# Expert records in one region per expert, and only filled tiles processed from a list that runs across images

**Profile.** The page is one execution under the profiler, slowest core; times in us unless marked ns, Lnnn a source line. Parts: engine busy times, 40 slices in busy tenths (PEclk is TensorE's granted clock), DMA queues, the critical chain, the costliest instruction groups (busy, mean ns, idle before and its releaser), DMA issues.

```text
span 4215.6 us, 76041 instructions
## 1 busy us (share of the span) xinstructions
PE 3799.3 (90%) x26064; PEld 2264.8 (54%) x26064; DVE 3471.4 (82%) x5742; ACT 2924.2 (69%) x5922; POOL 1314.0 (31%) x1068
## 2 busy tenths in 40 slices
PE   7998989899898998989899898999989899898974
PEld 2655646465464655646465464645646465464653
DVE  7878879788897979879788897979879788897972
ACT  5858768586775858768586775858678586776842
POOL 1123305142241523305142241523305142241426
PEclk9999999999999999999999999999999999999986
DMA  5000203021030301203021030200203021030001
GB/s 98 12 19 25 49 8 67 18 55 29 10 59 16 61 23 27 50 9 61 15 49 26 7 54 14 55 20 20 44 9 55 14 44 26 5 51 14 19 22 30
DMA packets 174775, 136.04 MB, mean 32 GB/s; under 512 B 78463, under 2 KB 153675, under 8 KB 174408
## 3 DMA queue, kind: packets, MB, share of 16 engines
q0 software_dynamic: 43728, 76.65, 10.3%
q1 hardware_dynamic: 129990, 53.55, 5.1%
q10 hardware_dynamic: 690, 0.98, 0.1%
HBM read 89.84 MB, written 60.40 MB: 36 GB/s over the span
## 4 chain that ended last, share of the span: by engine, by line
PE 59%; DVE 23%; ACT 10%; issue 7%; POOL 1%; DMA 0%; SPq 0%; DVEq 0%; POOLq 0%; ACTq 0%
PE ps L764 18%; PE ps L736 16%; DVE att L1472 6%; PE ps L613 5%; PE ps L627 4%; PE ps L713 4%; DVE att L1470 4%; PE ps L701 3%; PE ps L642 3%; ACT att L1044 2%; PE ps L793 2%; DVE flat L1204 2%; ACT att L1041 2%; ACT th L936 2%; DVE st L1169 1%
## 5 line engine op out<-in xcount | busy, mean ns | idle before, releaser
L1472 DVE TENSOR_TENSOR att<-att 128x785 f16<-128x785 f32 x1600 | 1552.6, 977 | 160.6 <-ACT att L1044 104.0
L1044 ACT ACTIVATE att<-ps 128x785 f32<-128x785 f32 x1600 | 1329.5, 832 | 170.7 <-PE ps L736 125.6
L764 PE MATMUL ps<-att,v 128*128 128x393 f16 (+1 forms) x6400 | 1347.9, 333 | 63.4 <-ACT ctxT L1033 31.8
L736 PE MATMUL ps<-kA 128*128 128x393 f16 (+1 forms) x3200 | 1059.5, 331 | 34.8 <-ACT att L1044 19.3
L736 PE MATMUL ps<-kB,kA 128*128 128x393 f16 (+1 forms) x3200 | 1058.9, 331 | 0.0
L575 POOL DMA_INDIRECT out_dram<-fo,fidx x560 | 678.0, 1211 | 1094.5 <-DVE fo L1518 845.2
L764 PEld LDWEIGHTS ps<-att,v 128*128 128x128 f16 x6400 | 605.9, 98 | 576.3 <-DVE att L1472 83.4
L563 POOL DMA_INDIRECT expert_records<-rec,slot x400 | 486.2, 1216 | 1225.4 <-DVE slot L1375 1108.4
L1470 DVE CAST att<-att 128x785 f16<-128x785 f32 x1008 | 591.0, 586 | 94.7 <-ACT att L1044 52.9
L1041 ACT ACTIVATE att<-ps 128x785 f16<-128x785 f32 x592 | 494.3, 835 | 153.6 <-PE ps L736 144.3
L936 ACT ACTIVATE th<-ps,b2c 128x784 f32<-128x784 f32 x320 | 286.9, 913 | 284.9 <-PE ps L628 159.6
(11 more groups left out here) (193 smaller groups left out, 3598.9 us busy)
## 6 DMA issues: line engine op xcount, KB each, us to landing
frec<-expert_records SPq DMA_DIRECT2D x70, 528.0 KB
xpa<-in_x_dram POOLq DMA_DIRECT2D x30, 784.0 KB, 12.1
xpb<-in_x_dram POOLq DMA_DIRECT2D x30, 784.0 KB, 19.8
out_dram<-rec SPq DMA_DIRECT2D x16, 768.0 KB
out_dram<-fo,fidx POOLq DMA_INDIRECT x560
expert_records<-rec,slot POOLq DMA_INDIRECT x400
expert_records<-fillrec POOLq DMA_DIRECT2D x1, 2112.0 KB, 14.0
att<-in_L_ffn_w_dram SPq DMA_DIRECT2D x2, 512.0 KB
```

What stands on the lines that cost most here:

```text
L736: last = nc.tensor.matmul(dst, kA[:, P * m:P * m + P], keys[:, u * UQ + off:u * UQ + off + n], start=keys is kA, stop=keys is kB)
L764: last = nc.tensor.matmul(dst, v3[:, m, 0:2 * D], part[:, k % HR, off:off + n], start=m == 0 and part is eh, stop=m == NT - 1 and part is el)
L1044: nc.scalar.activation(e32[:, g % ER, :], pair(2 * (g % 2)), ACT.Exp, scale=float(D) ** -0.5, accum_out=rs[:, m, u:u + 1]).then_inc(s_exp, 1)
L1472: nc.vector.tensor_tensor(el[:, g % HR, :], e32[:, g % ER, :], eh[:, g % HR, :], ALU.subtract).then_inc(s_el, 1)
```

**Old kernel.**

| what the page says | value |
|---|---|
| time, median of three | 4215.96 us |
| the profiled execution: its time, its span | 4217.4 us, 4215.6 us |
| busy: TensorE matmuls (PE) | 3799.3 us, 90% |
| busy: VectorE (DVE) | 3471.4 us, 82% |
| busy: ScalarE (ACT) | 2924.2 us, 69% |
| busy: GpSimd (POOL) | 1314.0 us, 31% |
| chain that ended last: PE, DVE, ACT, issue | 59%, 23%, 10%, 7% |
| loads of expert records | 70 of 528.0 KB |
| first fill of the records | one of 2112.0 KB, 14.0 us to land |

**Reference program.**

```python
h = token_stage(x)                       # 3x3 unfold, gate, W1, W2, W3
h = concatenate([cls_tok, h], axis=1)    # B, 3137, 64
h = h + attention(layernorm(h))          # softmax(x x^T / 8) x
# experts, on layernorm(h), T = B * 3137 rows
idx = argmax(softmax(x @ gate_w + gate_b)); prb = probs[idx]
pos = position of the row among the rows of its expert, over all images
kept = pos < C                           # C = ceil(1.25 * T / E)
hmid = relu(buf[e] @ w1[e] + b1[e])      # 64 -> 256
y = (hmid @ w2[e] + b2[e]) * prb * kept  # 256 -> 64, then nan_to_num
h = h + y
```

**Modification.** Each expert gets a fixed region of 7936 rows for all images, all filled with an empty record at the start (eight fills and one more of 128 rows in place of one of 4096 rows). A row's place is its expert's region and the count so far. Only tiles that are full become entries of a list (row of the tile, expert), held in a table of 56 places; 24 entries are taken in an attention (three groups), and the rest waits for the next one. Part-filled tiles are processed only after the last image, where the list is worked off in seven groups. Attention 0 has no group, attention 1 has two. A group is loaded by eight transfers from rows read at run time. The steps of the groups in an attention are set anew, the expert work of a step goes ahead of its V products, the vector pieces that make the list replace those of the old table, and the check for old records is dropped from the finish. The diff, cut to its core:

```diff
-    FT = (N + E * (P - 1)) // P
     GT = 8
-    HT = 2 * GT
-    assert FT == 2 * HT
-    LT = 3 * HT
-    FINISH = 9
+    MAIN = 3
+    KEEP = MAIN * GT
+    W_TAB = 56
+    LAST = W_TAB // GT
+    REGION = -(-CAP // P) * P
+    FILL = E * REGION
+    def groups(i):
+        if i < 2:
+            return (1, 2) if i else ()
+        return tuple(range(MAIN if i < B else LAST))
+    def groups_ahead(i):
+        return sum(len(groups(k)) for k in range(i))
+    def number(i, q):
+        return groups_ahead(i) + groups(i).index(q)
+    FINISH = 8
     RLAG = 2
-    TURN_STEPS = (17, 35, 53, 71)
-    HIDDEN_STEPS = tuple(range(s + 2, s + 2 + 2 * GT, 2) for s in TURN_STEPS)
-    FINISH_STEPS = tuple(range(s + 19, s + 19 + FINISH) for s in TURN_STEPS)
+    TURN_STEPS = (14, 49, 72)
+    HIDDEN_STEPS = (tuple(range(16, 48, 4)), (51, 54, 56, 59, 61, 64, 66, 69), tuple(range(74, 90, 2)))
+    FINISH_STEPS = (tuple(range(47, 47 + FINISH)), tuple(range(73, 73 + FINISH)), tuple(range(91, 91 + FINISH)))
...
-    recs = nc.dram_tensor("expert_records", (FT * P, REC), F32, kind="Internal").ap()
+    recs = nc.dram_tensor("expert_records", (FILL + P, REC), F32, kind="Internal").ap()
...
+            for e in range(E):
+                sp.dma_start(recs[REGION * e:REGION * (e + 1), :].rearrange("(p r) c -> p r c", p=P),
+                             fillrec[:, :].unsqueeze(1).broadcast_to([P, REGION // P, REC])).then_inc(s_fill, 16)
+            sp.dma_start(recs[FILL:FILL + P, :], fillrec[:, :]).then_inc(s_fill, 16)
...
-            def load_pair(first, half):
-                for r in range(2):
-                    sp.wait_ge(f_o, first + (r + 1))
-                    g = 2 * half + r
-                    sp.dma_start(frec[:, r, :, :],
-                                 recs[P * GT * g:P * GT * (g + 1), :].rearrange("(g p) c -> p g c", p=P)
-                                 ).then_inc(f_ld[r], 16)
...
+            def load_group(i, q):
+                n = number(i, q)
+                if q:
+                    sp.wait_ge(s_row, i)
+                    sp.wait_ge(s_scat, i * (16 * NT))
+                if n >= 2:
+                    sp.wait_ge(f_o, n - 1)
+                at = GT * q if q else KEEP
+                rows = nc.values_load_multi_w_load_instructions(
+                    rowt[0:1, at:at + GT], engines=[sp.engine], min_val=0, max_val=FILL,
+                    skip_runtime_bounds_check_because="made on the chip from counts held to the capacity")[1]
+                for t in range(GT):
+                    sp.dma_start(frec[:, n % 2, t, :], recs[bass.ds(rows[t], P), :]).then_inc(f_ld[n % 2], 16)
+            for b in range(B):
+                if b:
+                    load_group(b, 1)
+                    load_group(b, 2)
+                    load_group(b + 1, 0)
                 write_rows(b)
-            sp.wait_ge(s_scat, (B - 1) * (16 * NT))
-            load_pair((B - 1) * 4 + 2, 0)
-            load_pair((B - 1) * 4 + 4, 1)
-            write_rows(B - 1)
-            sp.wait_ge(s_scat, B * (16 * NT))
-            load_pair(B * 4 + 2, 0)
-            load_pair(B * 4 + 4, 1)
+            for q in range(1, LAST):
+                load_group(B, q)
...
             def scatter_image(b):
-                for r in range(2):
-                    pool.wait_ge(f_ld[r], b * 32 + 48)
+                if not b:
+                    pool.wait_ge(s_fill, 16 * (E + 1))
...
-            for b in range(0, B - 1):
-                next_image(b)
+                for q in groups(i):
+                    scatter_group(i, q)
+            for b in range(B):
+                if b < B - 1:
+                    next_image(b)
+                if b:
+                    scatter_image(b - 1)
                 scatter_results(b)
                 record_low(b)
-                scatter_image(b)
-            scatter_results(B - 1)
-            record_low(B - 1)
             scatter_image(B - 1)
             scatter_results(B)
...
+                    for q in groups(b):
+                        if g - RLAG in HIDDEN_STEPS[q]:
+                            t = HIDDEN_STEPS[q].index(g - RLAG)
+                            result(b, q, t, experts[t])
+                        if g == TURN_STEPS[q]:
+                            experts = turn_records(b, q)
+                        if g in HIDDEN_STEPS[q]:
+                            t = HIDDEN_STEPS[q].index(g)
+                            hidden(b, q, t, experts[t])
...
                         last.then_inc(s_pv, 1)
-                    for q in range(4):
-                        if g - RLAG in HIDDEN_STEPS[q]:
-                            t = HIDDEN_STEPS[q].index(g - RLAG)
-                            result(b, q // 2, q % 2, t, experts[t])
-                        if g == TURN_STEPS[q]:
-                            experts = turn_records(b, q // 2, q % 2)
-                        if g in HIDDEN_STEPS[q]:
-                            t = HIDDEN_STEPS[q].index(g)
-                            hidden(b, q // 2, q % 2, t, experts[t])
...
-            for p in range(1, 3):
-                for r in range(2):
-                    last_group(p, r)
+            for q in range(1, LAST):
+                last_group(q)
...
+                whole = 0.5 / P - 0.5 + (0.0 if b < B - 1 else (P - 1) / P)
                 link(nc.vector.tensor_copy(n, pre[:, :, NT]))
-                link(nc.vector.tensor_scalar(tiles, n, 1.0 / P, (P - 1) / P - 0.5 + 0.5 / P, ALU.mult, ALU.add))
-                link(nc.vector.tensor_copy(emi[:, :], tiles))
-                link(nc.vector.tensor_copy(tiles, emi[:, :]))
+                link(nc.vector.tensor_tensor(total, seen[:, :], n, ALU.add))
+                link(nc.vector.tensor_scalar(filled, total, float(CAP), 1.0 / P, ALU.min, ALU.mult))
+                link(nc.vector.tensor_scalar(filled, filled, whole, None, ALU.add))
+                link(nc.vector.tensor_copy(emi[:, :], filled))
+                link(nc.vector.tensor_copy(filled, emi[:, :]))
             def place_ends(b):
...
+                link(nc.vector.tensor_tensor(starts, filled, full[:, :], ALU.subtract))
+                link(nc.vector.tensor_tensor_scan(ends, ones, starts, 0.0, ALU.mult, ALU.add))
+                link(nc.vector.tensor_tensor(starts, ends, starts, ALU.subtract))
+                link(nc.vector.tensor_scalar(lo, length, float(-KEEP), float(GT), ALU.add, ALU.max))
+                link(nc.vector.tensor_tensor(length, lo, ends[:, E - 1:E], ALU.add))
...
+            def place_base(b):
+                link = placec.link
+                link(nc.vector.tensor_tensor(rowb, full[:, :], starts, ALU.subtract))
+                link(nc.vector.tensor_scalar(rowb, rowb, float(P), None, ALU.mult))
+                link(nc.vector.tensor_tensor(rowb, rowb, erowf[:, :], ALU.add))
+                link(nc.vector.tensor_copy(full[:, :], filled))
+                link(nc.vector.tensor_tensor(kpos[:, :], tpos[:, :], lo.broadcast_to([P, W_TAB]), ALU.subtract))
+            def place_from(b):
+                placec.link(nc.vector.tensor_tensor(ehot[:, :, :], over(kpos[:, :], E), each(starts), ALU.is_ge))
+            def place_upto(b):
+                link = placec.link
+                link(nc.vector.tensor_tensor(eprod[:, :, :], over(kpos[:, :], E), each(ends), ALU.is_ge))
+                link(nc.vector.tensor_tensor(ehot[:, :, :], ehot[:, :, :], eprod[:, :, :], ALU.subtract))
...
             def place_experts(b):
                 link = placec.link
-                link(nc.vector.tensor_tensor(ehot[:, :, :], tileno[:, :, :],
-                                             ends.unsqueeze(1).broadcast_to([P, FT, E]), ALU.is_ge))
-                link(nc.vector.tensor_reduce(ejf[:, :], ehot[:, :, :], AX_X, ALU.add))
+                link(nc.vector.tensor_tensor(eprod[:, :, :], ehot[:, :, :], each(eidx[:, :]), ALU.mult))
+                link(nc.vector.tensor_reduce(app[:, 0, :], eprod[:, :, :], AX_X, ALU.add))
+            def place_firsts(b):
+                link = placec.link
+                link(nc.vector.tensor_scalar(kpos[:, :], kpos[:, :], float(P), None, ALU.mult))
+                link(nc.vector.tensor_tensor(eprod[:, :, :], over(kpos[:, :], E), each(rowb), ALU.add))
+            def place_starts(b):
+                link = placec.link
+                link(nc.vector.tensor_tensor(eprod[:, :, :], eprod[:, :, :], ehot[:, :, :], ALU.mult))
+                link(nc.vector.tensor_reduce(app[:, 1, :], eprod[:, :, :], AX_X, ALU.add))
+            def place_merge(b):
+                link = placec.link
+                old, new = tab[:, (b + 1) % 2], tab[:, b % 2]
+                link(nc.vector.tensor_copy(new[:, :, W_TAB - KEEP:W_TAB], app[:, :, W_TAB - KEEP:W_TAB]))
+                link(nc.vector.tensor_tensor(new[:, :, 0:W_TAB - KEEP], old[:, :, KEEP:W_TAB],
+                                             app[:, :, 0:W_TAB - KEEP], ALU.add))
+                if 0 in groups(b + 1):
```

(123 more changed lines are left out.)

149 lines of the change are left out of this document (60 added, 89 removed).

**Effect.** New time over old: 1.0097, so slower.

The changed kernel takes 4257.8 us (median; 4255.1 to 4259.0) against 4216.9 us: 1.0097 times the time before, with a 95% interval of 1.0079 to 1.0114. It is slower by 41 us with 152 expert tiles less.

What follows compares the result with a forecast made beforehand. The prediction had TensorE leading the waits, VectorE close behind and taking over as limit in steps 23 to 34. It summed -56 (fourteen attentions) - 8 (attention 1) - 20 (attention 0) + 30 (end) = -54 us: 4162 us, range 4100 to 4222.

Steps and rivals of the forecast that it cites:

- Eight tiles are worth 8 us to TensorE: In each of fourteen attentions: eight expert tiles fewer, at an estimated 1.0 us real time each, save TensorE 8 us.
- VectorE keeps its load: In an attention: one finish less, about 4.8 us, against about 7 us more table work; VectorE limits steps 23 to 34.
- 4 us saved in each of fourteen attentions: Attentions other than 0 and 1: 4 us saved each, with some help from expert tiles filling TensorE's wait, 56 us.
- the attention with two groups: Attention 1, which loses 16 expert tiles: about 8 us saved.
- The turn that waits: New records' turn, moved up to step 49, waits for scatters and loads; only in the slower case, not the sum.
- The strongest way to the other side: VectorE limits throughout and the record turn waits; fourteen attentions lose 2 us each, about 4246 us; chance of slower 0.16.
- The end: After the last scatter: six groups in place of four at 12.6 us each, 25 us more, about 30 with later loads.
- the allowance of 5 us for loads of eight pieces: At the end: later loads of eight pieces raise the added time from 25 to about 30 us.
- Attention 0: Loses all 32 expert tiles, then waits only for exponentials and casts: about 20 us saved; longer fill on idle queues.
- The order of expert work and V products: In the attentions: expert tiles fill TensorE's wait ahead of the V products, some help within the 4 us saved each.

**Why the prediction was wrong.**

**The main cause.** The forecast was 4162 us, faster; the kernel took 4257.8, slower by 41 us. Of the 95 us between, 80 lie in the attentions 1 to 15: 64 us were to be saved there, and 16 were lost. With fewer tiles they take 178.9 us each in place of 177.8, for two reasons that hide each other. First, VectorE got back as work on the list what it lost in finishes: 161.25 us busy in an attention before, 161.78 after, and the 12 steps in which the list is made went from 19.8 to 27.0 us. Second, a group is now loaded in eight pieces behind the image's record scatters, and lands later than TensorE comes to the turn of these records, which is also placed earlier. The turn waits 1.2 to 2.9 us in each of these attentions. With the load made one transfer again, and the list and the wait for the scatters kept, the kernel took 4218.4 us against 4253.0 with eight (both load empty rows, which alone changed the time by 5 us): this second cause is worth 35 us, 28 of them in the attentions. The first is why nothing is gained then: with neither the wait for the scatters nor the list the kernel took 4113.6 us, with the list alone put back 4220.8. The mixes, which the forecast put at nothing, are another 21 of the 95 us.

**What could not have been seen by removing one thing.** Without the list alone the kernel took 4270.9 us, more than with it. The chain from the slots (step 22) over 25 scatters (39 us) and the load to the turn at step 49 takes 46.7 us, and with the list in them the steps from 23 to 49 had been nearly as long; without it TensorE came 7 us earlier to the turn and waited 8.4 us in place of 1.3 (in attention 4), with a clock that fell to half in the wait and stayed there for some 5 us behind it.

**Eight tiles are worth 8 us to TensorE: not the step that failed.** The prediction took 1.0 us of real time a tile, and from it 8 us for an attention. Without list and wait an attention takes 169.6 us on average, 8.2 us under the 177.8 before; the old table's few operations (3.3 us of VectorE's work) are missing there as well, so the figure is an upper one. TensorE's busy time in an attention fell by 5.9 us (169.60 to 163.71). The 8 us are thus at the upper end of what the runs allow, and a miss of 2 us there would not have turned the result.

**VectorE keeps its load: right, and then not used.** The prediction set a finish of 4.8 us against about 7 us more of table work, called VectorE the limit of steps 23 to 34, and still counted 4 us saved in each of fourteen attentions, 56 us. This is the step that failed. Its sizes were near: in attention 4 the finishes fell by 5.5 us, and the list took 6.9 us more than the old table (10.2 in place of 3.3). By them there was nothing to save. The fourteen attentions lost 14 us together, and the attention with two groups lost 1.7 us where 8 were to be saved. That VectorE's work sets the length, the runs show: with no wait at the turn, taking the list away took 7.8 us from VectorE's busy time (161.82 to 153.98 us in attention 4) and 7.4 us from an attention, while TensorE's busy time fell by 1.7 us only. The stretches of attention 4 agree: between before and after, VectorE's busy time changed by +6.9, -5.2, +3.6 and -4.7 us in steps 23 to 35, 35 to 47, 47 to 55 and 55 to 73, and their lengths by +7.2, -5.8, +3.4 and -3.5 us.

**The turn that waits: named, but left out of the sum.** The sum put the wait at the turn at nothing. The strongest way to the other side, with a chance of 0.16 of a slower kernel, named both causes, no gain and 2 us lost in each attention, and came to 4246 us. The attentions lost 1 us each; most of what it missed lies in the mixes. The trace before had the numbers to see that it was likely: scatters through 82.4 us after step 0, and the turn at 93.3 us. Now that the turn stands four steps earlier, TensorE is ready for it 5.2 us behind the scatters (in attention 4), in which one transfer of 3.8 us fits and eight pieces, which landed 6.4 us behind the scatters (0.69 us for the row numbers, the issues 0.52 us apart, 1.87 us to the last landing), do not. The Trainium skill, in "DMA: Bandwidth & Descriptors", section "Latency and other measured facts", gives about 0.6 us as the floor of a `tensor_load`, the instruction that reads the row numbers; the trace agrees, with 0.69 us for it.

**The end: right.** Two more groups behind the last scatter, and later loads, were to cost 30 us; the end grew by 31.1 us, with 13.1 us a group. With the load made one transfer the end was 6 us shorter, so the allowance of 5 us for loads of eight pieces was right too.

**Attention 0: right in kind, larger.** Without any group it was to save 20 us and saved 29.6 (176.4 to 146.8 us). With 33 MB of fills beside it nothing there waited for them, as forecast.

**The mixes: not in the sum.** They grew by 1.4 us each, 21 us together. About 0.5 us of one is TensorE coming later out of the attention: the first `th` of ScalarE ends 2.50 us after step 99 in place of 1.94. Another 0.9 us are two small VectorE operations near the end, 0.46 and 0.78 us in place of 0.17 each, that run while GpSimd issues the loads of the next image, which stood in the next attention before. The one mix without such loads grew by 0.5 us only. The time at half clock does not explain the growth: without the list most mixes had 10.2 us at a granted clock of 0.5, as before the change, and still took 76.3 us in place of 74.8. It may explain why the mixes of the changed kernel differ among themselves (75.3 to 77.2 us). All this is read from the traces; no run moved the loads back, so it is not tested. It is no part of either cause above: the run without list and wait still has mixes of 76.1 us.

**The order of expert work and V products: no effect.** It was to help a little; with the expert work put back behind the V products the kernel took 4259.0 us.

**What to carry to other kernels.**

Follow a buffer from the work that fills it to the engine that needs it, and write down when each link ends, beside the step that needs it; work taken away ahead of that step saves no more than the slack there. Where bookkeeping replaces work, add it up engine by engine, and not for the busiest alone: here TensorE was busy 170 of 178 us and lost 6, but VectorE, busy 161, kept its load, and the attention did not get shorter. When two limits of similar length lie in parallel, take them away singly and together; one alone can show nothing, or the wrong sign.

**What the runs showed of the hardware.**

A short wait of TensorE can cost more than itself. In five of the attentions of the changed kernel, where it waited 1.9 to 2.9 us at the turn, 3.4 us at a granted clock of 0.5 (1.2 GHz) follow, and steps 47 to 55 took up to 19.3 us in place of 16.7; in the ten others no half clock follows. With the list taken out TensorE waited 8.4 us, and the clock fell within the wait, in attention 4 for 10.2 us; the granted clock of its steps 47 to 55 is 0.80. The Trainium skill, in "TensorE: Matmul & The Clock Gate", section "Part 1: The HAM clock gate", calls the throttled clock the default that activity releases; the traces fit, with 0.5 in or behind these long waits and 1.0 again in the work that follows, but no run here tests it.

A transfer cut into eight pieces did not pay eight landings: the landing of 1.87 us was paid once, and the pieces cost their issue, 0.52 us each on one queue, of which 0.33 us is the issuing instruction and 0.07 us two register instructions for its row. Scatters of 128 records followed each other on GpSimd 1.53 us apart inside an attention, where VectorE was busy 97% of that time (attention 4), and 1.30 us apart at the end of the program, where it was busy 28%.

Two VectorE operations on 8 elements a partition took 0.46 and 0.78 us in place of 0.17 beside GpSimd's issues of transfers, and each ended within 0.1 us of the end of one; the operations of 0.69 us next to them kept their length. No run took the issues away to test it.
